# Layer 0 experts: an expert's four scatters in two pairs, each behind its own pair of weighted tiles

## The diff under test

`combine` waits for the first pair of weighted tiles, issues their two scatters, waits for the second pair and issues the other two. Before, one wait for both pairs stood ahead of all four. `land`, a count on a semaphore that nobody waits for, now stands ahead of each pair.

```diff
             def combine(e):
                 pool.wait_ge(f_out, 16 * ST * e)
-                pool.wait_ge(ye_done, 2 * (e + 1))
-                land(pool, k)
                 for t in range(ST):
+                    if t % 2 == 0:
+                        pool.wait_ge(ye_done, 2 * e + t // 2 + 1)
+                        land(pool, k)
                     nc.gpsimd.indirect_dma_start(f_rows, bass.IndirectOffsetOnAxis(k.slot_row[:, e, t:t + 1], 0), ye[:, t, :], None,
                                                  compute_op=ALU.add).then_inc(f_out, 16)
```

## The computation

```python
expert_weights, token_indices = top_k(expert_probs, cap)        # 16 experts, 64 rows of each of 8 sequences
expert_inputs = vmap(lambda h, i: h[i])(hidden_states, token_indices)
gate  = silu(einsum('becd,edf->becf', expert_inputs, w1))
value = einsum('becd,edf->becf', expert_inputs, w2)
expert_out = einsum('becf,efd->becd', gate * value, w3)
weighted = expert_out * expert_weights[..., None]
output = vmap(combine)(token_indices, weighted)                 # zeros((s, d)).at[idx].add(vals)
```

## Where the time went without the edit

| | before |
|---|---|
| median of three executions | 1764.38 us |
| the profiled execution | 1758.33 us |
| its span in the trace | 1756.6 us |
| mean granted TensorE clock | 0.947 |
| TensorE matmul busy | 1572.0 us (89%) |
| VectorE busy | 1165.9 us (66%) |
| ScalarE busy | 920.6 us (52%) |
| GpSimd busy | 752.8 us (43%) |
| the scatters of `ye` (64) | 100.7 us, 1574 ns each |

### Its profile

The page is one execution under the profiler, slowest core; times in us unless marked ns, Lnnn a source line. Parts: engine busy times, 40 slices in busy tenths (PEclk is TensorE's granted clock), DMA queues, the critical chain, the costliest instruction groups (busy, mean ns, idle before and its releaser), DMA issues.

```text
span 1756.6 us, 26981 instructions
## 1 busy us (share of the span) xinstructions
PE 1572.0 (89%) x9510; PEld 1133.2 (65%) x9510; DVE 1165.9 (66%) x1839; ACT 920.6 (52%) x1427; POOL 752.8 (43%) x707
## 2 busy tenths in 40 slices
PE   6579999999999549954999999999999999999975
PEld 3257767867877426632677777777777777777631
DVE  5747567567567246747766666777777777777657
ACT  2335545545545223311555556767677767677645
POOL 6406335335434245412323223555656555555410
PEclk9899999999999968985999999999999999999976
DMA  6715536446334268855333344766676666667474
GB/s 218 239 37 116 149 96 141 125 96 144 73 80 101 24 209 284 297 192 135 108 101 113 104 125 134 197 164 184 167 183 172 176 180 177 186 165 198 104 195 153
DMA packets 218918, 265.38 MB, mean 151 GB/s; under 512 B 19616, under 2 KB 160416, under 8 KB 218784
## 3 DMA queue, kind: packets, MB, share of 16 engines
q1 hardware_dynamic: 191904, 227.92, 43.2%
q0 software_dynamic: 26880, 35.73, 11.4%
HBM read 174.30 MB, written 88.75 MB: 150 GB/s over the span
## 4 chain that ended last, share of the span: by engine, by line
PE 38%; SPq 4%; DVE 3%; DMA 2%; ACT 2%; issue 1%; POOL 0%; DVEq 0%; ACTq 0%
PE a_hidden_bank L93 16%; PE a_bank L93 8%; PE a_bank L1516 5%; PE a_max_bank L1485 5%; PE a_score_bank L1506 3%; DMA a_ka<-qk 2%; SPq L1308 2%; SPq L1312 1%; PE a_max_bank L1531 1%; PE a_bank L1523 1%; DVE a_w20lo L1822 1%; ACT a_xThi L1664 1%; DVE a_neg_max L1781 1%; ACT a_prob L1642 0%; DVE a_raw L1829 0%
## 5 line engine op out<-in xcount | busy, mean ns | idle before, releaser
L1642 ACT ACTIVATE a_prob<-a_score_bank 128x1024 f32<-128x1024 f32 x240 | 246.4, 1027 | 245.8 <-PE a_score_bank L1506 197.3
L1781 DVE TENSOR_REDUCE a_neg_max<-a_max_bank 128x2 f32<-128x1024 f32 x249 | 304.2, 1222 | 86.5 <-PE a_max_bank L1485 79.8
L1438 POOL DMA_INDIRECT fs<-a_y,a_token x80 | 126.8, 1584 | 184.8 <-ACT a_y L1690 161.5
L1485 PE MATMUL a_max_bank<-a_ka,a_qa 48*128 48x512 f32 x498 | 127.9, 510 | 21.5 <-DVE a_neg_max L1781 12.4
L1516 PE MATMUL a_bank<-a_prob,a_va 128*32 128x512 f32 x1024 | 145.1, 640 | 0.7 <-ACT a_prob L1642 0.6
L597 POOL DMA_INDIRECT f<-e_ye,c_slot_row x64 | 100.7, 1574 | 84.5 <-issue 64.5
L1804 DVE SCALAR_TENSOR_TENSOR a_tg<-a_tg,a_hidden_bank 128x512 f32<-128x512 f32 x112 | 76.8, 686 | 82.2 <-ACT a_tg L1652 82.2
L1506 PE MATMUL a_score_bank<-a_qa,a_ka 50*128 50x512 f32 x480 | 100.8, 416 | 4.5 <-ACT a_prob L1642 2.4
L697 DVE TENSOR_TENSOR e_h<-e_bank,e_sge 128x512 f32<-128x512 f32 x64 | 44.3, 692 | 89.1 <-ACT e_sge L503 84.5
L356 PE MATMUL e_bank<-m_wqkv,x_rows 128*128 128x512 f32 (+1 forms) x256 | 90.0, 495 | 10.4 <-DVE e_qkv L637 9.1
L1485 PEld LDWEIGHTS a_max_bank<-a_ka,a_qa 48*128 48x128 f32 x498 | 48.0, 189 | 67.7 <-DVE a_neg_max L1781 26.1
(11 more groups left out here) (351 smaller groups left out, 4786.3 us busy)
## 6 DMA issues: line engine op xcount, KB each, us to landing
a_raw<-in_W SPq DMA_DIRECT2D x120, 512.0 KB
e_raw<-in_w SPq DMA_DIRECT2D x48, 512.0 KB, 3.9
a_qa<-qk SPq DMA_DIRECT2D x192, 64.0 KB
a_ka<-qk SPq DMA_DIRECT2D x192, 64.0 KB
xs<-c_pad SPq DMA_DIRECT2D x20, 516.0 KB
a_xg<-xs SPq DMA_DIRECT2D x20, 516.0 KB, 4.8
qk<-p_hi SPq DMA_DIRECT2D x32, 256.0 KB, 5.8
qk<-p_lo SPq DMA_DIRECT2D x32, 256.0 KB, 5.5
```

What stands on the lines that cost most here:

```text
L1438: nc.gpsimd.indirect_dma_start(f_rows, bass.IndirectOffsetOnAxis(token[x % 4][:, t:t + 1], 0), y[:, t, :], None, compute_op=ALU.add).then_ ...
L1485: nc.tensor.matmul(max_bank(g, m)[:, s, :], qa[q][rows, p, t * P:(t + 1) * P], ka[q][rows, p, :], start=True, stop=True).then_inc(p1_ps, 1)
L1642: nc.scalar.activation(prob[j % 2][:, 2 * p:2 * p + 2, :], score_bank(g, u)[:], ACT.Exp, scale=float(D) ** -0.5).then_inc(p_done, 1)
L1781: nc.vector.tensor_reduce(neg_max[:, g % 2, :, T * p + t], max_bank(g, m)[:], AX.X, ALU.max, negate=True).then_inc(mx_done, 1)
```

## A guess before measuring

The stage's end was taken to hang on ScalarE's weighting, four scatters, their landing and the next stage's first load. A gain of 2.87 us less 0.41 us, about 2.5 us, gave 1761.9 us, within 1760.6 to 1764.3 us.

## Timing with the edit

Run time stayed within half a per cent, down by 0.19%.

With the split the kernel took 1759.88 us (median of 22 executions, 1754.13 to 1765.78); the kernel before, run 22 times beside it, took 1763.55 us (1759.29 to 1766.68). The ratio is 0.9981, with a 95% interval of 0.9973 to 0.9989: between 1.9 and 4.8 us faster, most likely 3.4 us, or 0.19%.

A forecast was written before the change was run, and what follows sets the result against it.

The forecast's parts named there:

- the last expert's scatters alone: End of the stage: first scatter starts behind the first pair of weighted tiles, 2.87 us earlier; net gain about 2.5 us.
- No gain from the middle turns: Middle of the stage: scatters and next fetch move ahead by up to about 3 us; no gain expected.
- The rival that these turns would collide with VectorE or the loads: Seven or so middle turns: about 1 us each on TensorE's path, about 1769 us; slower by over 0.2% had chance 0.05.
- less the second wait and count: Last expert's combine: the added wait and count cost 0.71 - 0.30 = 0.41 us, taken off the 2.87 us gain.
- the start of the sum and the range around it: Whole kernel: a gain of about 2.5 us gives 1761.9 us, within 1760.6 to 1764.3 us.
- the 0.2% band: Whole kernel's time: within 0.2% of the kernel before, chance 0.82; faster by over 0.2% 0.13, slower 0.05.

The follow-up runs named there:

- run 22: Not a run's label: the unchanged kernel before was executed 22 times beside the changed one, median 1763.55 us.

## Afterwards

### Why the prediction was right in its mechanism and wrong in its size

The prediction was 1761.9 us, a gain of about 2.5 us at the end of the stage and none in the middle, with a range of 1760.6 to 1764.3 us. Measured were 1759.88 us, 0.72 us below the range, and a ratio of 0.9981 (0.9973 to 0.9989).

**The main cause, as forecast, is the last expert's scatters alone.** Behind the last expert nothing is left to cover them: the next stage's first load waits until they have landed. With the split their first one starts behind the first pair of weighted tiles, 2.88 us earlier, and the stretch from that pair to the load fell from 16.75 to 13.87 us. From the stage's first scatter to the next stage's first load it took 478.00, 478.09 and 478.71 us in the three profiles with the last expert's wait split, and 480.91 and 481.44 us in the two that have it whole. With only the last expert's wait split the kernel took 1759.03 us against 1763.57 us, a ratio of 0.9974 (0.9961 to 0.9987); with the other fifteen split and the last one whole it took 1763.23 us, a ratio of 0.9999 (0.9988 to 1.001). With the last expert's scatters left out the end of the stage got shorter by 13.6 us and the program by 13.4 us (11.1 to 15.9 us), so a shift at this place is carried to the end, one to one within that interval.

**No gain from the middle turns: right.** In the turns that the weighted tiles had held, GpSimd's idle time ahead of the scatters fell from 3.53 to 0.76 us, but from the stage's first scatter to the last expert's first weighted pair it took 463.29 us after and 463.32 us before. By the program, TensorE needs neither the scatters nor, so early, the gathers behind them. The rival that these turns would collide with VectorE or the loads, at 1 us each, fell with the same pair of numbers; the ratio of 0.9999 alone would leave room for 2 us.

**The step that failed, first: "less the second wait and count, which I put at 0.71 - 0.30 = 0.41 us".** The 0.71 us stood between the mixer's factors and the first scatter, and the prediction laid what is above 0.30 us to the wait and the count. They cost nothing where the wait was already met: the third scatter followed the second after 0.30 us in the kernel after, as any scatter does. A gap of that length shows where GpSimd has to wait: with the last split alone the second pair came later, and the third scatter started 0.78 us behind it. So the term was 0 and not 0.41 us, and the gain by the rows was the whole 2.88 us (0.16%), not 2.5 us.

**The step that failed, second: the start of the sum and the range around it.** The 2.5 us were taken off the median of three executions of the kernel before, 1764.38 us, which lay within 0.74 us of each other. Twenty-two executions of that kernel spread over 7.4 us with a median of 1763.55 us, so the sum started 0.83 us too high. The range left 1.3 us below the forecast. The start and the wait together used up 1.2 us of that: with both put right the forecast is 1763.55 - 2.88 = 1760.67 us, at the range's lower edge, and the measured time lies another 0.79 us lower.

**What stays open.** These 0.79 us have no cause in the rows: the medians lie 3.67 us apart and the ratio's best value is 3.4 us, above the 2.88 us of the rows. The interval (1.9 to 4.8 us) holds 2.88 us, so no second cause is needed. One is possible: in the profile with the last split alone TensorE's granted clock fell to 0.50 in the last `down` steps, the second pair came 4.03 us behind the first, and the split then saved two whole scatters, 3.70 us. It was so in one profile of six; how often it happens in unprofiled executions wasn't tried. The interval also reaches over the edge of the 0.2% band to which the prediction gave a chance of 0.82: that the ratio fell inside that band, by 0.01%, is in part luck.

### What to carry to other kernels

Work that nothing waits for in a loop's body can still stand in the open behind its last turn. There, start each piece behind its own input. By the rows of this case the gain is the shorter of the pieces' spacing and the work moved ahead (2.88 us of spacing against 3.70 us for two scatters; 4.03 against 3.70 us where the clock fell), and within the noise one split in the last turn brought what sixteen did. And before a range is drawn around a gain of 0.2%, look at how far executions of one kernel spread; three that agree say little.

### What the runs showed of the hardware

**The tail of an accumulating scatter is long.** In the changed kernel GpSimd's last scatter ended at 611.58 + 1.55 = 613.13 us, and 5.99 us passed until GpSimd went on and the next stage's load was issued. With the last scatters left out the way from the last weighted tiles through the barrier took 0.26 us, so by estimate about 5.7 us of that tail is the landing. The view of the DMA engines in this kernel from 606 to 620 us (40 slices of 0.35 us, busy share in tenths):

```profile
DMA  0000009892096950698800979200000000000000
```

The recorded transfers end near 615.1 us, some 4.0 us ahead of the load at 619.11 us. The Trainium skill's page "DMA: Bandwidth & Descriptors" (section "Anatomy of one DMA — SWDGE (gpsimd) path") says that most of the fixed cost of a DMA is the wait until the last byte is confirmed in the target memory, above all in HBM, and puts that fixed cost at about 2.0 us. The trace agrees in kind, as far as no transfer is recorded in the tail; what happens in it no run shows. Its 4.0 us, some 0.26 us of them the barrier, are about twice the page's figure, and the measurement decides.

**TensorE's clock can fall in the middle of a burst.** In the kernel with the last expert's wait split alone, by window (columns: window, length, PE, PEld, DVE, ACT and POOL busy with counts, granted TensorE clock, DMA share, GB/s):

```profile
598.00:600.00 2.00, 2.00 (x15) 2.00 (x16) 0.00 (x0) 0.00 (x0) 0.00 (x0) 0.87 0.00 0
600.00:602.00 2.00, 2.00 (x11) 2.00 (x11) 0.00 (x0) 0.84 (x2) 0.03 (x1) 0.50 0.00 0
602.00:604.00 2.00, 2.00 (x16) 2.00 (x15) 0.00 (x0) 0.00 (x0) 1.70 (x2) 0.78 0.00 0
```

TensorE was busy through all three windows, and the granted clock went to 0.50, its 1.2 GHz level, and back. The same windows of the five other profiles show 1.00. Ahead of it TensorE had worked in bursts, waiting up to 1.7 us for the last expert's `up` results between them, as in the other profiles too, so the rows don't show why it fell in this one alone. It made the second pair of weighted tiles 1.15 us later (4.03 us behind the first, where the others have 2.88 us).
